# Second layer of a graph network: single heads over all targets, the node mean from the summed input, the row exponential on compact rows

### What does this kernel compute?

```python
# h = relu(layernorm(x)), 4 heads of D = 64, ALPHA = 0.2
q = (h @ W).reshape(B, N, H, D)
e_src = jnp.einsum('bnhd,d->bnh', q, a_src)
e_dst = jnp.einsum('bnhd,d->bnh', q, a_dst)
e = e_src[:, :, None, :] + e_dst[:, None, :, :]
e = jnp.where(e >= 0, e, ALPHA * e)
e = jnp.where((adj > 0)[None, :, :, None], e, -9e15)
attn = softmax(e, axis=2)
h_prime = jnp.einsum('bijh,bjhd->bihd', attn, q)
x = x + elu(h_prime.reshape(B, N, H * D))
```

### What was edited?

A unit is now one head over all 2048 targets, so that `weigh` is one operation of 2048 columns in place of two of 1024. The mean of q over the nodes comes from the sum of h over the nodes (which ScalarE accumulates while it copies the transposed h) times W: four matmuls of one column in place of 32 of 256 columns. It is added for lone nodes when VectorE copies the numerators out of PSUM (`take_num`, which ScalarE did before), in place of eight operations on `y` per unit. The exponential of the rows is made on compact rows (128 x 64) before they go through DRAM, and three heads are broadcast at the end of the batch before. The layer norm's statistics, the prep groups and the end groups stand behind other tiles; the input is loaded in four pieces.

```diff
@@ units and where groups stand
-    NH = KT * N // HW
+    NH = HEADS
-    ROWS, MEAN = G_PREP - 2, G_PREP - 1
+    MEAN, ROWS = G_PREP - 2, G_PREP - 1
-            behind[n * NT + 2 + k].append(("end", n - 1, k))
-    for i, t in enumerate((31, 32, 33, 37)):
-        behind[t] += [("prep", 2 * i), ("prep", 2 * i + 1)]
+            behind[n * NT + 1 + k].append(("end", n - 1, k))
+    for i in range(G_TR // 2):
+        behind[27 + i] += [("prep", 2 * i), ("prep", 2 * i + 1)]
     for i in range(G_PJ // 2):
-        behind[38 + i] += [("prep", G_TR + 2 * i), ("prep", G_TR + 2 * i + 1)]
-    behind[49].append(("prep", ROWS))
-    behind[53].append(("prep", MEAN))
+        behind[37 + i] += [("prep", G_TR + 2 * i), ("prep", G_TR + 2 * i + 1)]
+    behind[46].append(("prep", MEAN))
+    behind[54].append(("prep", ROWS))
...
@@ SyncE, batch
-                spread_s(b, (2, 3))
+                    spread_s(b, (3,))
                 if nxt:
-                    sp.wait_ge(u_ready[1], b + 1)
+                    sp.wait_ge(u_ready[3], b + 1)
                     sp.sem_inc(waited, 1)
-                    sp.dma_start(hv[:], rows_of(x1, b + 1)).then_inc(x_in, 16)
+                    for k in range(X_IN):
+                        tiles = slice(k * NT // X_IN, (k + 1) * NT // X_IN)
+                        sp.dma_start(hv[:, tiles, :], rows_of(x1, b + 1)[:, tiles, :]).then_inc(x_in[k], 16)
+                load_part(b, 0, first)
...
                     rows_out(b + 1)
-                    sp.wait_ge(p_ready, b * TB + TB // 2)
+                    sp.wait_ge(p_ready, b * TB + 3 * NT)
                     sp.sem_inc(waited, 1)
-                    spread_s(b + 1, (0, 1))
+                    spread_s(b + 1, (0, 1, 2))
...
@@ ScalarE
+                    nc.scalar.activation(hT[:, k % KT, (k // KT) * IW:(k // KT + 1) * IW], pj[:, bank, :], ACT.Copy,
+                                         accum_out=h_part[:, k % KT, k // KT:k // KT + 1]).then_inc(prep_free, 1)
...
-            def make_r(b, heads):
-
-                for hd in heads:
-                    act.wait_ge(s_in[hd], 16 * b + 16)
-                    nc.scalar.activation(r[:, hd, :], r[:, hd, :], ACT.Relu, bias=top[:, hd:hd + 1]).then_inc(relu_r, 1)
-                    act.wait_ge(relu_r, b * HEADS + hd + 1)
-                    nc.scalar.activation(r[:, hd, :], r[:, hd, :], ACT.Exp, scale=ALPHA - 1.0).then_inc(r_ready, 1)
+            def make_r(b):
+
+                act.wait_ge(tops_scaled, b + 1)
+                for hd in range(HEADS):
+                    last = nc.scalar.activation(r_c[:, hd, :], sd[:, :, hd], ACT.Relu, bias=top[:, hd:hd + 1])
+                last.then_inc(relu_r, 1)
+                act.wait_ge(relu_r, b + 1)
+                nc.scalar.activation(r_c[:], r_c[:], ACT.Exp, scale=ALPHA - 1.0).then_inc(r_ready, 1)
...
@@ VectorE
-                cols = slice((n % 2) * HW, (n % 2 + 1) * HW)
-                for k in range(2):
-                    hd = 2 * (n // 2) + k
-                    last = nc.vector.scalar_tensor_tensor(p[:, jt % PB, k, :], r[:, hd, cols], q[:, hd, jt:jt + 1],
-                                                          mask[:, jt, cols], ALU.max, ALU.mult)
-                last.then_inc(p_ready, 1)
+                nc.vector.scalar_tensor_tensor(p[:, jt % PB, :], r[:, n, :], q[:, n, jt:jt + 1], mask[:, jt, :],
+                                               ALU.max, ALU.mult).then_inc(p_ready, 1)
+
+            def take_num(b, n):
+
+                if n == 0:
+                    dve.wait_ge(mean_kept, b + 1)
+                dve.wait_ge(p_used, PB + (b * NH + n + 1) * NT)
+                nc.vector.scalar_tensor_tensor(num_s[:, n % 2, :, :], lone_b[:], mean_c[:, n:n + 1], num[:, n % 2, :, :],
+                                               ALU.mult, ALU.add).then_inc(num_copied, 1)
...
-                for t in range(2 * TK):
-                    last = nc.vector.scalar_tensor_tensor(y[:, t, :], mean_v[:, (n // 2) * P:(n // 2 + 1) * P],
-                                                          alone[:, t:t + 1], y[:, t, :], ALU.mult, ALU.add)
-                last.then_inc(y_step, 1)
+                dve.sem_inc(y_step, 1)
...
@@ VectorE, batch
-                    if n % 2 == 0:
-                        dve.wait_ge(r_ready, b * HEADS + n + 2)
+                    dve.wait_ge(s_in[n], 16 * b + 16)
                     for jt in range(NT):
                         weigh(b, n, jt)
                         i = n * NT + jt
-                        if i in (4, 5):
-                            make_u(b, i - 2)
-                        if jt == 6 and not (first and n == 0):
+                        if not (first and n == 0):
                             bb, nn = (b, n - 1) if n else (b - 1, 3)
-                            finish_sums(bb, nn, [at[("end", n - 1, k)] for k in range(G_END)])
-                        if jt == 9 and not (first and n == 0):
-                            finish_elu(*((b, n - 1) if n else (b - 1, 3)))
...
+                            if jt == 3:
+                                take_num(bb, nn)
+                            if jt == 6:
+                                finish_sums(bb, nn, [at[("end", n - 1, k)] for k in range(G_END)])
+                            if jt == (12 if n == 1 else 10):
+                                finish_elu(bb, nn)
+                        if i == 3:
+                            make_u(b, 3)
...
-                            if 10 <= i < 10 + NT:
-                                if i == 10:
-                                    dve.wait_ge(x_in, 16 * b + 16)
-                                stats_of(i - 10)
-                            if i == 26:
+                            if 5 <= i < 5 + NT:
+                                if (i - 5) % (NT // X_IN) == 0:
+                                    dve.wait_ge(x_in[(i - 5) * X_IN // NT], 16 * b + 16)
+                                stats_of(i - 5)
+                            if i == 20:
                                 aggregate(b + 1)
-                            if i == 28:
+                            if i == 22:
                                 make_shift(b + 1)
-                            if i == 49:
-                                take_s(b + 1)
+                            if i == 48:
+                                take_d(b + 1)
                             if i == 50:
                                 scale_top(b + 1)
-                            if i in (52, 53):
-                                make_u(b + 1, i - 52)
+                            if i == 53:
+                                make_u(b + 1, 0)
+                            if i == 60:
+                                make_u(b + 1, 1)
+                            if i == 62:
+                                make_u(b + 1, 2)
...
@@ TensorE
-                    for t in range(NT):
-                        last = nc.tensor.matmul(pj[:, bank, 0:F], ones[:], hv[:, t, :],
-                                                start=(t == 0), stop=(t == NT - 1))
...
+                    for pr in range(HEADS // 2):
+                        for kt in range(KT):
+                            last = nc.tensor.matmul(pj[:, bank, pr:pr + 1], wx[:, kt, pr * P:(pr + 1) * P],
+                                                    h_sum[:, kt:kt + 1], start=(kt == 0), stop=(kt == KT - 1))
...
                         for ib in range(2):
                             for k in range(2):
-                                nc.tensor.matmul(num[k * D:(k + 1) * D, s, ib, :],
-                                                 u[:, jt, pr * P + k * D:pr * P + (k + 1) * D],
-                                                 p[:, jt % PB, k, ib * IW:(ib + 1) * IW], start=(jt == 0), stop=end)
+                                i0 = (2 * k + ib) * IW
+                                nc.tensor.matmul(num[k * D:(k + 1) * D, s, ib, :], u[:, jt, n * D:(n + 1) * D],
+                                                 p[:, jt % PB, i0:i0 + IW], start=(jt == 0), stop=end)
+                        for c in range(4):
+                            last = nc.tensor.matmul(den[c * 32:(c + 1) * 32, s, :], g32[:, jt, n, :],
+                                                    p[:, jt % PB, c * IW:(c + 1) * IW], start=(jt == 0), stop=end)
```

More of the change, by code:

```diff
@@ L791, in layer1 @@
     M_IN = 4
-    ROWS, MEAN = G_PREP - 2, G_PREP - 1
-    assert NH == 4 and KT == 2 and NT == 16
+    MEAN, ROWS = G_PREP - 2, G_PREP - 1
+    assert NH == 4 and KT == 2 and NT == 16 and N == 4 * IW
     behind = {t: [] for t in range(TB)}
@@ L868, in layer1 @@
         x_begun = [sem(f"b_x_begun{k}") for k in range(X_IN)]
-        x_in = sem("b_x_in")
+        x_in = [sem(f"b_x_in{k}") for k in range(X_IN)]
         xr_in = [sem("b_xr_in0"), sem("b_xr_in1")]
@@ L885, in layer1 @@
         q_taken = sem("b_q_taken")
-        u_ready = [sem("b_u_ready0"), sem("b_u_ready1")]
+        u_ready = [sem(f"b_u_ready{i}") for i in range(HEADS)]
         s_out = sem("b_s_out")
```

(139 more changed lines are left out.)

63 lines of the change are left out of this document (26 added, 37 removed).

### What did one profiled run look like?

How to read it: one execution, slowest core, us unless ns; L and a number is a source line. 1 busy time by engine, 2 the same in 40 slices (tenths; PEclk the granted TensorE clock), 3 DMA queues, 4 the chain that set the end, 5 groups by cost and what they waited for, 6 DMA issues and landing times. The chain is left out here.

```text
span 4924.0 us, 64232 instructions
## 1 busy us (share of the span) xinstructions
PE 4662.0 (95%) x21736; PEld 1617.7 (33%) x21736; DVE 3920.4 (80%) x5066; ACT 2330.8 (47%) x3170; POOL 1458.6 (30%) x709
## 2 busy tenths in 40 slices
PE   6999999999999999999999996899999999999998
PEld 3334234234234234234234233232323232232322
DVE  7777877877877877877877876779788888879798
ACT  6675675575575575575575573222212122222220
POOL 2454454454454454454454462000000000000000
PEclk9999999999999999999999998999999999999999
DMA  7101201201201201201101202211112020202110
GB/s 260 26 1 43 60 1 44 60 1 44 60 1 44 59 2 44 57 4 44 55 6 26 56 5 71 69 36 51 53 35 70 26 70 18 70 18 70 35 44 18
DMA packets 178160, 216.46 MB, mean 44 GB/s; under 512 B 9488, under 2 KB 147088, under 8 KB 171664
## 3 DMA queue, kind: packets, MB, share of 16 engines
q1 hardware_dynamic: 177808, 211.92, 14.1%
HBM read 123.54 MB, written 38.01 MB: 33 GB/s over the span
## 5 line engine op out<-in xcount | busy, mean ns | idle before, releaser
L284 POOL TENSOR_TENSOR a_both<-a_e 128x1024 f32<-128x1024 f32 x512 | 1217.6, 2378 | 1536.8 <-ACT a_e L348 983.0
L348 ACT ACTIVATE a_e<-a_e 128x1024 f32<-128x1024 f32 x1024 | 1081.3, 1057 | 948.3 <-DVE a_e L466 909.6
L1167 DVE SCALAR_TENSOR_TENSOR b_p<-b_r,b_q,b_mask 128x1024 f32<-128x1024 f32 x1024 | 1248.3, 1278 | 122.0 <-PE b_den L1352 119.7
L466 DVE SCALAR_TENSOR_TENSOR a_e<-a_sc,a_limit 128x1024 f32<-128x1024 f32 x1024 | 1202.4, 1215 | 158.2 <-PE a_sc L684 143.0
L1346 PE MATMUL b_num<-b_p,b_u 128*64 128x512 f32 x4096 | 1010.3, 615 | 73.9 <-DVE b_p L1167 68.0
L694 PE MATMUL a_num<-a_e,a_v 128*64 128x512 f32 x4096 | 991.8, 605 | 8.1 <-DVE a_part L474 8.1
L683 PE MATMUL a_sc<-a_q_st,a_kh_st 128*128 128x512 f16 x2048 | 779.1, 380 | 46.4 <-DVE a_e L466 39.1
L684 PE MATMUL a_sc<-a_q_st,a_kl_st 128*128 128x512 f16 x2048 | 776.2, 379 | 0.0
L704 PE MATMUL a_den<-a_both,a_ones 128*64 128x512 f32 x2048 | 530.3, 596 | 34.0 <-POOL a_both L284 34.0
L1352 PE MATMUL b_den<-b_p,b_g 128*32 128x512 f32 x4096 | 549.8, 609 | 0.0
L1346 PEld LDWEIGHTS b_num<-b_p,b_u 128*64 128x64 f32 x4096 | 251.4, 137 | 691.2 <-issue 482.6
(11 more groups left out here) (123 smaller groups left out, 3290.1 us busy)
## 6 DMA issues: line engine op xcount, KB each, us to landing
b_r<-s_rows SPq DMA_DIRECT2D x32, 1024.0 KB, 6.4
a_kh_st<-a_k_hi SPq DMA_DIRECT2D x128, 128.0 KB, 2.3
a_kl_st<-a_k_lo SPq DMA_DIRECT2D x128, 128.0 KB, 2.4
a_xr<-x SPq DMA_DIRECT2D x8, 2048.0 KB, 14.5
b_xr<-x SPq DMA_DIRECT2D x32, 512.0 KB, 4.0
out<-b_xr SPq DMA_DIRECT2D x32, 512.0 KB, 3.2
a_h<-x SPq DMA_DIRECT2D x7, 2048.0 KB, 8.8
x<-a_o SPq DMA_DIRECT2D x7, 2048.0 KB, 8.5
```

The source lines that it names most:

```text
L284: nc.gpsimd.tensor_tensor(both[:], e[:, s, :, :], e[:, s + 1, :, :], ALU.add).then_inc(both_ready, 1)
L348: nc.scalar.activation(slot, slot, ACT.Exp, scale=float(D) ** -0.5).then_inc(p_ready, 1)
L466: nc.vector.scalar_tensor_tensor(e[:, jt % (2 * JC), :, :], sc[:, 2 * (jt % 2):2 * (jt % 2) + 2, :], -EDGE, spread(limit[:, jt % NT, ib * ...
L1167: last = nc.vector.scalar_tensor_tensor(p[:, jt % PB, k, :], r[:, hd, cols], q[:, hd, jt:jt + 1], mask[:, jt, cols], ALU.max, ALU.mult)
```

### What were the times without the change?

| | before |
|---|---|
| median of 3 runs | 4926.8 us (4924.17 to 4927.03) |
| profiled execution | 4925.86 us, span 4924.0 us |
| PE busy | 4662.0 us (95%) |
| DVE busy | 3920.4 us (80%) |
| ACT busy | 2330.8 us (47%) |
| POOL busy | 1458.6 us (30%) |
| granted TensorE clock, mean | 0.988 |

### What happened to the run time?

New time over old: 0.974, so faster.

The changed kernel takes 4797.74 us (median of 4, 4796.55 to 4798.35) against 4925.49 us of the kernel before in the same session: ratio 0.974, 95% interval 0.9724 to 0.9757. The gain of 128 us is larger than the 108 us forecast, and the time lies just under the range of the prediction (4800 us).

What follows compares the result with a forecast made beforehand. TensorE was taken as the limit, busy 222.06 of 232.00 us per batch. (7 + 8) us x 7 batches = 105, and 3 us in the last: 4926.8 - 108 = 4819 us, between 4800 and 4854 us.

Steps and rivals of the forecast that it cites:

- the mean on TensorE: Second layer, TensorE: four one-column matmuls replace the mean's 32 per batch; certain saving of 7 us per batch.
- VectorE's lighter load: VectorE, per batch: 32 small operations and 64 second weighing starts go, four numerator copies come; net about 10 us less.
- the finish that moves into the wait: Behind the layer norm: a head's finish goes into VectorE's wait, which it reaches with a longer lead; no separate size.
- Its rival: Row exponential before store and broadcasts: landing over 20 us late stalls every batch, about 4945 us; slower given 0.03.
- the size of the idle time that goes: TensorE, per batch: about 8 of 12 us idle and slow time go; loop restart and tighter transpose order keep the rest.
- The last batch: Eighth batch of the second layer, which prepares no next one: 3 us less.
- The prediction's estimate: VectorE's weighing: 64 second starts per batch go, about 0.1 us each.

### Why was the prediction too cautious?

**The main cause of the gain.** In the kernel before, two engines took turns at the limit. From one batch to the next 231.39 us passed, with TensorE busy for 220.45 and idle for 10.94; after the change 213.20 us, with 211.56 busy and 1.64 idle. Of these 18.2 us, 9.3 are idle time, nearly all of it waits for tiles and sums from VectorE (about 9.5 us before, 0.4 after); 6.1 are the node mean (57.3 to 8.3 us in eight batches); the other 2.8 are the same matmuls in less time, 2.3 of them one tile that ran at half clock behind the longest wait. That wait came from the layer norm: VectorE waits for GpSimd's `rstd`, and TensorE then runs out of weighed tiles. The idle time went for two reasons together: VectorE has 11.6 us less to do per batch (192.54 to 180.90), and the finish of a head (VectorE's work on the sums of the unit before) no longer stands ahead of that wait but in it. The placement alone, in the kernel before, with no work removed, brought 46 us (4926.19 to 4880.09); putting only VectorE's load back into the changed kernel cost 43 us (4797.74 to 4840.98); putting only the old mean back cost 55 us (to 4853.05).

**Right: direction and most of the mechanism.** The prediction named the mean on TensorE, VectorE's lighter load and the finish that moves into the wait. All three hold. For VectorE it counted a net of about 10 us less per batch; 11.6 was measured. Its rival, that the broadcast rows of the exponential land too late and every batch stalls, didn't come: VectorE's waits after the change show no row load among them, and TensorE's batch has only two idle times, of 0.42 and 1.23 us.

**Wrong: the size of the idle time that goes.** This is the step that failed. The prediction counted about 12 us of idle and slow time per batch, let 8 go, and kept 4 for the restart of the loop and for the end groups (TensorE's transposes of the sums), which now need a longer lead of VectorE. In the batch compared above there were 13.7 us (10.94 idle and 2.8 slower work) and 1.64 stayed: 1.23 at the restart, 0.42 at the end groups. So 12.1 us went, not 8; the mean gave 6.1, not 7, because the new one isn't free (1.0 us per batch). Together that is 18.2 us in that batch, and 17.5 on average over seven, against 15: 17 of the missing 20 us. The prediction gave no figure for either of the two things that it let stay, and made no count of the lead. In the changed kernel TensorE has three tiles ready when VectorE has weighed its last tile ahead of the wait, and the next one is done 0.7 us before it is needed.

**Right in the end, wrong by itself: the mean as a certain gain.** The prediction called 7 us per batch certain because TensorE was busy for 222 of 232 us. In the changed kernel that holds: the same matmuls put back cost 55 us. Alone, in the kernel before, the new mean brought only 20.7 us (4927.15 to 4906.47): TensorE then came to the restart of the loop while two broadcasts of 1024 KB were on their way, stood still for 3.77 us in place of 1.16, and ran at half clock behind that. The mean and a move of these broadcasts by twelve tiles brought 38.2 us together (4926.48 to 4888.28). The change itself issues one broadcast at that place, not two, and TensorE's pause there is 1.23 us.

**The last batch.** 3 us were forecast, without a working, and 5.5 came (207.0 to 201.5 us). About 1.8 us of it lie behind the last matmul of a weighed tile (14.4 to 12.6 us to the end), where the eight small operations of 2.19 us, which added the mean to lone nodes, are gone. The rest isn't traced.

**Left open.** Alone in the kernel before, the placement brought 46 us, leaving out VectorE's small operations 29 (4927.15 to 4898.11) and the new mean 21 (38 with the broadcasts moved): 96 to 113 of 128 us. These parts act on the same waits, so their sum is no account of the whole. Three things weren't tried by themselves: the lighter weighing in the kernel before (one operation of 2048 columns in place of two; it needs the new units), the move of the broadcasts, and the exponential on compact rows, which takes ScalarE from 51.53 to 35.92 us per batch. Nor was the old placement put back into the changed kernel. VectorE's own pause at the restart (3.31 us before, none after) isn't the cause: with the mean alone it is gone as well, and TensorE still waits 5.69 us behind the layer norm.

### What carries over to other kernels?

Where two engines hand tiles to each other through a few buffers, read the lead at each place where one of them waits for a third: how many tiles are finished ahead, how long the wait is, and what stands between. Moving work that is due anyway into such a wait, or taking it from in front of it, can be worth as much as removing work (46 us here without one instruction less). A saving on the busiest engine brings it earlier to whatever comes next in the pass, so look at what is on its way there: with two large transfers at the loop's restart the new mean brought 1.2 us per pass of the loop, with them moved 5.0. Price a saving alone and together with the others.

### What was not expected of the hardware?

- An idle time of TensorE can cost more than its length. Granted clock in short stretches of the kernel before, around the 5.77 us of idle time (PEclk, the third number from the end, in shares of full speed):

```profile
3649.00:3651.90 2.90, 2.90 (x20) 0.64 (x16) 0.00 (x0) 0.00 (x0) 0.14 (x1) 1.00 0.00 0
...
3657.75:3661.40 3.65, 3.65 (x12) 0.80 (x14) 3.65 (x4) 3.65 (x9) 0.00 (x0) 0.50 0.00 0
```

  After the idle time eight matmuls ran at 0.50 (1.2 of 2.4 GHz) and took 3.68 us in place of 1.94; in the next tile they took 1.94 again. The Trainium skill (TensorE: Matmul & The Clock Gate, Part 1) says that the lower clock is the default state and that activity releases it; these rows agree. The length of the idle time alone doesn't tell whether the clock falls. In the kernel before, the same wait of 1.96 us ahead of tile 26 left the clock at 1.00 in one batch and was followed by 0.52 in the next:

```profile
3642.74:3644.60 1.86, 1.86 (x8) 0.48 (x8) 1.86 (x17) 0.00 (x0) 0.00 (x0) 1.00 0.08 23
3874.12:3877.70 3.58, 3.58 (x12) 0.79 (x12) 3.58 (x19) 0.00 (x0) 0.00 (x0) 0.52 0.38 111
```

  With the placement alone changed, it was 1.00 behind one idle time of 2.96 us and 0.50 behind another of the same length, a batch later; behind 3.51 us, with VectorE's load put back, it was 0.50.

- Transfers can hold an engine at the restart of a loop. In the kernel with the new mean alone, two broadcasts of 1024 KB were issued 5.3 us before TensorE came to the restart, and it paused for 3.43 to 4.29 us in five passes; with them issued twelve tiles later, for 0.98 to 1.45 us. TensorE went on 1.7 to 2.0 us after a transfer of 16 KB on an instruction queue had landed, in all 40 restarts of eight kernels, and only with those broadcasts on their way did that transfer begin after TensorE's last matmul. The broadcasts don't explain VectorE's pause at the same place in the kernel before (3.31 us; 16.7 us in five restarts): there they were issued 0.1 us after VectorE's last tile of the batch, with the mean alone they were too, and VectorE didn't pause.

- One weighing of 2048 columns takes 2345 ns and two of 1024 take 2 x 1278. The difference of 211 ns isn't what a second operation costs in the stream, since the operations overlap: from one tile to the next without a wait it was 2.39 us before (ten operations in a row in 12.05 us) and 2.26 us after (six in 13.66 us), so 0.13 us by this working. The prediction's estimate was 0.1 us.
